# Another order of the work in a decoder's second half: scan, cross-attention and feed-forward in each turn, and where chunk 0 of the scan is prepared

### What does this kernel compute?

```python
x = _layernorm(x + _L0_attn_ref(x, ...))        # gated linear attention and a GELU feed-forward
x = _layernorm(x + _L0_xattn_ref(x, ctx, ctx))  # cross-attention, 16 heads, 77 keys
x = _layernorm(x + _L0_ffn_ref(x, ...))         # 8 experts, one for each token (top 1)
x = _layernorm(x + _L1_attn_ref(x, ...))        # Mamba block, below
x = _layernorm(x + _L1_xattn_ref(x, ctx, ctx))  # cross-attention as above, with biases
x = _layernorm(x + _L1_ffn_ref(x, ...))         # feed-forward, below

def _L1_attn_ref(x, ...):                       # 512 channels, 16 states each
    x_branch, z_branch = jnp.split(x @ in_proj_w.T, 2, axis=-1)
    x_conv = jax.nn.silu(conv4(x_branch))       # causal, 4 taps, one filter for each channel
    dt_lr, B_ssm, C_ssm = jnp.split(x_conv @ x_proj_w.T, [16, 32], axis=-1)
    dt = jax.nn.softplus(dt_lr @ dt_proj_w.T + dt_proj_b)
    # h = exp(dt * A) * h + dt * u * B ;  y = sum over the 16 states of h * C, + u * D
    y = _selective_scan(x_conv, dt, A, B_ssm, C_ssm, D_param)
    return (y * jax.nn.silu(z_branch)) @ out_proj_w.T

def _L1_ffn_ref(x, ...):
    h = silu(tlin(x, w1)) * tlin(x, w2)         # 256 -> 1024
    h = gelu(tlin(h, h1))                       # 1024 -> 1024
    h = gelu(tlin(h, h2))                       # 1024 -> 1024
    return tlin(h, w3)                          # 1024 -> 256
```

### What does the change do?

The change moves work in each engine's program and in the plan of the ring; no operation is added or taken out.

- In a turn, TensorE does the gate projection `z0` first, then the scan's output `mo`, then `c0`; between the scores of the first tile and their transposition (`turn_pe`) there are two 1024-wide products (`c2`, `c3`) where there was one, and between those of the second tile `d0` and `d1` where there was `d0`; `fo` of the feed-forward comes behind the transposition `xT2`.
- VectorE, ScalarE and GpSimd have their pieces of the scan and of the other blocks put in an order to suit; the states are cut at other places.
- Between the halves, the convolution of chunk 0 stands ahead of `rows_of`, `x_proj` takes the bank that the ring had there, and `dt_proj` and the softplus stand ahead of the query and the softmax.
- In SyncE's queue the B and C rows of chunk 0 are asked for earlier among the tiles of the pairs, and three of the weights later.

```diff
@@ -686,21 +686,21 @@
                                                 h0=KH // MPB, gelu=4, y2=1), lb, M.r, 1)
             NP = KH // MPB
 
-            pre_ring = make_ring("first", [("xd", "dve", 1), ("dt0", "act", 1), ("dt1", "act", 1), ("left out", None, 1)], 0, turns=1)
+            pre_ring = make_ring("first", [("left out", None, 1), ("dt0", "act", 1), ("dt1", "act", 1), ("left out", None, 1)], 0, turns=1)
 
             def body_ring(tag, base, turns, after, prev, states, nxt):
 
                 p, s, n = ("act" if prev else None), ("act" if states else None), ("act" if nxt else None)
-                plan = [("c0", p, 1), ("mo", "dve", 1), ("c1", p, 1), ("z0", s, 1), ("xTq", "act", 1), ("z1", s, 1), ("xq", "act", 1),
-                        ("c2", p, 1), ("s0_0", "dve", 2), ("s0_1", "dve", 2), ("xTm", n, 1), ("c3", p, 1), ("x0", n, 1)]
-                plan += [(f"pT0_{g}", "act", 1) for g in range(3)] + [("x1", n, 1), ("pv0", "act", 1), ("s1_0", "dve", 2), ("s1_1", "dve", 2)]
-                plan += [("d0", p, 1)]
-                plan += [(f"pT1_{g}", "act", 1) for g in range(3)] + [("d1", p, 1), ("pv1", "act", 1), ("ao", "dve", 1), ("d2", p, 1), ("d3", p, 1)]
-                plan += [("xd", n and "dve", 1), ("fo", p and "dve", 1), ("dt0", n, 1), ("dt1", n, 1), ("xT2", "act", 1),
-                         ("left out", None, 1)]
-                for j in range(NP):
-                    plan += [(f"a{j}", "act", 1), (f"b{j}", "dve", 1)]
-                return make_ring(tag, plan + [("left out", None, 1)], 4, RING, base, turns, after)
+                left = [("left out", None, 1)]
+                plan = [("z0", s, 1), ("mo", "dve", 1), ("c0", p, 1), ("xTq", "act", 1), ("z1", s, 1), ("xq", "act", 1), ("c1", p, 1)] + left
+                plan += [("s0_0", "dve", 2), ("s0_1", "dve", 2), ("xTm", n, 1), ("c2", p, 1), ("x0", n, 1), ("c3", p, 1)]
+                plan += [(f"pT0_{g}", "act", 1) for g in range(3)] + [("x1", n, 1), ("pv0", "act", 1)] + left
+                plan += [("s1_0", "dve", 2), ("s1_1", "dve", 2), ("d0", p, 1), ("d1", p, 1)]
+                plan += [(f"pT1_{g}", "act", 1) for g in range(3)] + [("d2", p, 1), ("pv1", "act", 1), ("ao", "dve", 1), ("xd", n and "dve", 1)]
+                plan += [("d3", p, 1), ("dt0", n, 1), ("dt1", n, 1), ("xT2", "act", 1), ("fo", p and "dve", 1)]
+                up = [(f"{g}{j}", r, 1) for j in range(NP) for g, r in (("a", "act"), ("b", "dve"))]
+                plan += up[:3] + left + up[3:7] + left + up[7:] + left * 2
+                return make_ring(tag, plan, 4, RING, base, turns, after)
 
             ring_1 = body_ring("turn_1", 0, 1, ring_tail, False, True, True)
             ring_loop = body_ring("turns", 1, NCH - 3, ring_1, True, True, True)
@@ -893,10 +893,10 @@
                         if hidden:
                             slices("f_h1", range(2 * k - 6, 2 * k - 4))
 
+                    bc_spread(it, NST // 2 - 1)
                     b = it // CPB + BATCH if isinstance(it, int) else sp.snap(it // CPB + BATCH)
                     SY["oaT"].wait(sp, c, 1)
                     load_kv(sp, b, s_kv_b)
-                    bc_spread(it, NST // 2 - 1)
                     if hidden:
                         slices("f_h2", range(0, 4))
                     if nxt:
@@ -914,30 +914,33 @@
                 pos_in(1)
                 bc_first(0)
                 bc_spread(0, 1)
-                for n in ("x1_Wq", "m_out", "x1_Wo", "f_w1", "f_w2"):
+                for n in ("x1_Wq", "m_out"):
                     weight(n)
                 keep_pos(NCH - 1)
                 bc_spread(0, 2)
+                bc_spread(0, 3)
                 Q = PAIRS
                 table_made(1)
                 tiles_in(Q + 0)
                 tiles_in(Q + 1)
-                bc_spread(0, 3)
+                bc_spread(0, 4)
                 tiles_in(Q + 2)
                 tiles_in(Q + 3)
-                bc_spread(0, 4)
                 load_kv(sp, BATCH, s_kv_b)
+                bc_spread(0, 5)
                 tiles_out(Q + 0)
                 tiles_in(Q + 4)
-                bc_spread(0, 5)
+                weight("x1_Wo")
+                bc_spread(0, 6)
                 tiles_out(Q + 1)
                 tiles_in(Q + 5)
+                weight("f_w1")
                 tiles_out(Q + 2)
                 tiles_in(Q + 6)
-                bc_spread(0, 6)
+                bc_spread(0, 7)
                 tiles_out(Q + 3)
                 tiles_in(Q + 7)
-                bc_spread(0, 7)
+                weight("f_w2")
                 tiles_out(Q + 4)
                 tiles_out(Q + 5)
                 bc_first(1)
...
@@ -1358,12 +1358,12 @@
                     for q in pairs[1:2]:
                         pair_moments(q, "1", c, True)
                         pair_norm(q, "1")
+                    if not nxt:
+                        scan_setup()
+                        conv(0, ring_e7, c)
                     rows_of(c)
                     for q in pairs[2:3]:
                         pair_hidden(q, "2", c)
-                    if not nxt:
-                        scan_setup()
-                        conv(0, ring_e7, c)
                     ffn_out(it)
                     for q in pairs[3:4]:
                         pair_hidden(q, "3", c)
@@ -1526,62 +1526,55 @@
...
                 c = NCH - 1
-                rows_kept(0, pre_ring, 0)
+                rows_kept(0, ring_e7, c - 1)
                 X.centre_dve(dve, c, 0, 0)
                 X.centre_dve(dve, c, 0, 1)
                 X.centre_dve(dve, c, 1, 0)
                 X.centre_dve(dve, c, 1, 1)
+                step_sizes(0)
+                weighted()
                 X.sums_dve(dve, c, 0, 0)
                 X.sums_dve(dve, c, 0, 1)
-                step_sizes(0)
-                weighted()
                 X.sums_dve(dve, c, 1, 0)
                 X.sums_dve(dve, c, 1, 1)
                 states(0, range(0, 2))
@@ -1917,102 +1910,102 @@
...
                 c = NCH - 1
                 X.transpose_act(act, c, "xTq")
+                steps_in(0, pre_ring, 0)
                 X.query_act(act, c)
-                steps_in(0, pre_ring, 0)
+                steps_out(0)
                 X.exp_act(act, c, 0, 0)
                 X.exp_act(act, c, 0, 1)
-                steps_out(0)
                 X.exp_act(act, c, 1, 0)
                 X.exp_act(act, c, 1, 1)
                 act.wait_ge(s_setup_b, 1)
@@ -2340,9 +2333,7 @@
                         ring.full.by(last)
 
                 turn(NCH - 1, False, [], ring_e, PAIRS - 1)
-                ring_e7.finish(pe)
                 X.ring = ring_tail
-                ring_tail.start(pe)
 
                 SM, SY = M.s, Y.s
 
@@ -2386,9 +2377,9 @@
                 def mlp_begin(c):
                     SY["xn"].wait(pe, c, 1)
                     Y.transpose_pe(pe, c, "xT2", y_1)
+
+                def gate_up(c, js):
                     SY["xT"].wait(pe, c, 2)
-
-                def gate_up(c, js):
                     for j in js:
                         Y.product(pe, c, f"a{j}", wb["f_w1"], j, Y.xT, KD)
                         Y.product(pe, c, f"b{j}", wb["f_w2"], j, Y.xT, KD)
@@ -2410,27 +2401,27 @@
 
                 def turn(it, prev=True, scan=True, nxt=True):
                     c = it - 1
+                    if scan:
+                        inner(it, Y.ring, c, "z", KI // MPB, [0])
+                    scan_out(c)
                     if prev:
                         hidden1(c - 1, c, 0)
-                    scan_out(c)
-                    if prev:
-                        hidden1(c - 1, c, 1)
-                    if scan:
-                        inner(it, Y.ring, c, "z", KI // MPB, [0])
                     cross_begin_1(c)
                     if scan:
                         inner(it, Y.ring, c, "z", KI // MPB, [1])
                     query_1(c)
                     if prev:
-                        hidden1(c - 1, c, 2)
+                        hidden1(c - 1, c, 1)
                     keys_wait(c)
                     Y.scores_pe(pe, c, 0)
                     if nxt:
                         scan_begin(it + 1, Y.ring, c)
                     if prev:
+                        hidden1(c - 1, c, 2)
+                    if nxt:
+                        inner(it + 1, Y.ring, c, "x", 0, [0])
+                    if prev:
                         hidden1(c - 1, c, 3)
-                    if nxt:
-                        inner(it + 1, Y.ring, c, "x", 0, [0])
                     Y.turn_pe(pe, c, 0)
                     if nxt:
                         inner(it + 1, Y.ring, c, "x", 0, [1])
@@ -2438,32 +2429,34 @@
                     Y.scores_pe(pe, c, 1)
                     if prev:
                         hidden2(c - 1, c, 0)
+                        hidden2(c - 1, c, 1)
                     Y.turn_pe(pe, c, 1)
                     if prev:
-                        hidden2(c - 1, c, 1)
+                        hidden2(c - 1, c, 2)
```

(113 more changed lines are left out.)

7 lines of the change are left out of this document (4 added, 3 removed).

### What did one profiled run look like?

How to read it: one execution, slowest core, us unless ns; L and a number is a source line. 1 busy time by engine, 2 the same in 40 slices (tenths; PEclk the granted TensorE clock), 3 DMA queues, 4 the chain that set the end, 5 groups by cost and what they waited for, 6 DMA issues and landing times. The chain is left out here.

```text
span 1852.4 us, 24695 instructions
## 1 busy us (share of the span) xinstructions
PE 1571.0 (85%) x7408; PEld 1324.4 (71%) x7408; DVE 1149.6 (62%) x2108; ACT 841.3 (45%) x1694; POOL 864.4 (47%) x638
## 2 busy tenths in 40 slices
PE   6999999989898766535689979989889899799987
PEld 5888888878787555424577867867777778677876
DVE  3466465464646576788777887786876778752210
ACT  2343334343443444444646656556556556442321
POOL 1112112112122266487796686776876856850000
PEclk9999999999999976777899999989999999899999
DMA  6502202232310325323411211211102112110000
GB/s 248 216 10 63 60 8 63 60 100 43 87 19 20 95 65 159 103 65 119 156 52 26 53 45 28 56 28 49 45 20 53 45 31 48 40 21 1 1 6 6
DMA packets 81594, 111.82 MB, mean 60 GB/s; under 512 B 39597, under 2 KB 53217, under 8 KB 78321
## 3 DMA queue, kind: packets, MB, share of 16 engines
q1 hardware_dynamic: 78352, 95.14, 18.7%
q10 hardware_dynamic: 864, 9.47, 1.2%
q0 software_dynamic: 2304, 6.32, 1.2%
HBM read 82.65 MB, written 28.25 MB: 60 GB/s over the span
## 5 line engine op out<-in xcount | busy, mean ns | idle before, releaser
L301 PE MATMUL psum<-h,sb_f_h 128*128 128x256 f32 x2048 | 460.1, 384 | 23.1 <-ACT h L1905 10.1
L301 PEld LDWEIGHTS psum<-h,sb_f_h 128*128 128x128 f32 x2048 | 393.0, 193 | 84.7 <-DVE xmlp_p L405 10.3
L1100 POOL TENSOR_TENSOR hc<-hs,cs 128x1024 f32<-128x1024 f32 x128 | 302.0, 2359 | 185.1 <-DVE hs L1457 171.7
L1457 DVE TENSOR_TENSOR_SCAN hs<-hs,h_carry,psum 128x256 f32<-128x256 f32 x512 | 340.5, 727 | 30.5 <-ACT hs L1867 16.2
L1105 POOL TENSOR_TENSOR y<-y,hc 128x1024 f32<-128x1024 f32 x128 | 305.2, 2385 | 26.9 <-issue 26.9
L1867 ACT ACTIVATE hs<-dt,sb_v_alog 128x256 f32<-128x256 f32 x512 | 216.3, 496 | 17.3 <-POOL hc L1100 7.2
L1452 DVE TENSOR_TENSOR psum<-psum,bs 128x1024 f32<-128x1024 f32 x128 | 156.8, 1225 | 53.6 <-DMA bs<-bc_dram 44.4
L1898 ACT ACTIVATE h<-psum,sb_v_s 128x256 f32<-128x256 f32 x128 | 53.7, 470 | 255.6 <-PE psum L301 254.9
L301 PE MATMUL psum<-xmlp_xT,sb_f_w 128*128 128x256 f32 x512 | 124.2, 407 | 10.4 <-ACTq L290 8.2
L301 PEld LDWEIGHTS psum<-xmlp_xT,sb_f_w 128*128 128x128 f32 x512 | 104.6, 206 | 28.8 <-ACT xmlp_xT L284 7.2
L353 PE MATMUL psum<-ident,xmlp_p 128*128 128x128 f32 (+1 forms) x160 | 33.8, 362 | 61.4 <-POOL xmlp_p L433 61.0
(11 more groups left out here) (262 smaller groups left out, 2898.6 us busy)
## 6 DMA issues: line engine op xcount, KB each, us to landing
bs<-bc_dram SPq DMA_DIRECT2D x64, 256.0 KB, 3.5
cs<-bc_dram SPq DMA_DIRECT2D x64, 256.0 KB, 4.2
we<-in_e_W SPq DMA_DIRECT2D x32, 384.0 KB, 3.7
rows_dram<-we ACTq DMA_DIRECT2D x6, 1542.0 KB, 11.2
rows_dram<-we SPq DMA_DIRECT2D x8, 1156.5 KB, 7.8
sb_f_h<-in_f_h SPq DMA_DIRECT2D x16, 512.0 KB, 6.8
xg<-rows_dram SPq DMA_DIRECT2D x32, 128.5 KB, 3.0
rows_dram<-xo SPq DMA_DIRECT2D x32, 128.0 KB, 2.5
```

The lines of the kernel that those rows point to most:

```text
L301: last = pe.matmul(ps[:, j * CH:(j + 1) * CH], w[:, k, m * P:(m + 1) * P], rhs[:, k, :], start=k == 0, stop=k == kt - 1)
L1100: SM["hc"].by(pool.tensor_tensor(out=hc[:], in0=hs[:, n % HS], in1=cs[:, k % 2, n % 2].unsqueeze(1).to_broadcast([P, KI, CH]), op=ALU.mult))
L1457: ins = dve.tensor_tensor_scan(h[:, j, :], h[:, j, :], b_n[:, j, :], h_carry[:, j, n:n + 1], ALU.mult, ALU.add)
```

### How long did it take before?

| what | value |
|---|---|
| median of 3 runs | 1854.01 us (1852.38 to 1854.16) |
| the profiled execution | 1854.11 us, span 1852.4 us |
| busy share of the span | PE 85%, PEld 71%, DVE 62%, POOL 47%, ACT 45% |
| 930 to 1530 us: PE busy in each 150 us | 137.58, 132.62, 132.89, 136.57 us |
| 930 to 1530 us: DVE busy in each 150 us | 119.54, 114.05, 119.41, 111.89 us |
| 740 to 880 us, in three stretches (50, 40, 50 us): PE busy | 26.61, 16.34, 24.58 us |
| the same: DVE busy | 36.98, 33.62, 42.05 us |
| the same: PE's granted clock | 0.75, 0.70, 0.73 |

### What did the forecast say?

TensorE was taken to set the pace in the turns, VectorE between the halves. Terms of 25 us (turns) plus 5 and 7 us (between the halves) made 37 us, so 1817 us; range 1785 to 1848 us.

### Did it help?

The edit saved 2.5% of the run time.

The kernel after takes 1806.2 us (median, 1805.84 to 1808.05) beside 1853.2 us before: a ratio of 0.9749, 95% interval 0.9732 to 0.9766, 47 us faster. The profiled execution took 1806.29 us, its span is 1804.6 us.

A forecast was written before the change was run, and what follows sets the result against it.

The forecast's parts named there:

- Both softmax waits close: In the turns, TensorE's waits for GpSimd's softmax scaling, 45.0 us from 950 us on, should close; 35 us expected to go.
- About 10 us come back: In the turns, about 10 us of new waits: the scan's norm and the transposition before the last products, both covered by less.
- The term of 25 us for the turns: TensorE's net gain in the turns: 35 us of softmax waits gone, less about 10 us coming back.
- A second product in each gap closes it: Between scores and transposition of each tile, a second 7.07 us product, twice as long as either wait (3.51 and 3.09 us).
- 5 + 7 us between the halves: Between the halves: chunk 0's scan some 5 us earlier; 7 us, half of two B-row waits (5.70, 8.09 us), saved.
- The strongest way to a slower kernel: `z0` opens 5 us in each of seven turns, softmax gaps move, pair tiles add 10 us net: about 1865 us; slower 0.16.

### Why was the prediction right, and which of its steps were wrong?

The forecast was 1817 us, 37 us faster; 1806.2 us were measured, 47 us faster. The direction held. The parts of the sum did not: the turns gave about twice their term and the stretch between the halves next to nothing, and that the total came near is in part luck, as the two errors stand against each other.

**Main cause.** In the second half TensorE sets the pace, and each turn became 8.4 us shorter (126.20 to 117.75 us, turns 3 to 6). Over turns 3 to 7 the span fell by 42.1 us: 18.0 us less idle time of TensorE and 24.1 us less busy time for the same matmuls, as its granted clock rose from 0.95 to 0.99. Two waits of 3.5 and 3.1 us a turn for the softmax had cost twice, once as waits and once as slow matmuls behind them: the product `x1` took 3.53 us behind the wait where its twin `x0`, the other half of the scan's input projection, took 1.89 us ahead of it (granted clock 0.68 in the 5.3 us behind the wait, 1.00 in the 8.8 us ahead of it). With the first wait of the old kernel filled by 3.45 us of useless matmuls a turn, `x1` took 1.89 us and the kernel became faster, 0.9949 of its time (0.9931 to 0.9968).
**"Both softmax waits close" was right.** TensorE's wait for the scaled softmax fell from 45.0 to 2.8 us in all, 42 us where 35 were expected. **"About 10 us come back" was too low, and named other places.** Waits opened for a bank of the scores (16.5 us in all), for banks of the gate products (10.6 us) and for the scan's gate (7.3 us). The scan's norm, which the forecast named, costs 2.6 us, and the transposition before the last products, which it also named, lost its wait (8.5 to 1.0 us), as `fo` now stands behind it. From 950 us on TensorE's idle time fell by 23.9 us, so some 18 us came back, and the net is close to the 25 us of the term: 7 us more went and 8 us more came back than forecast.

**The term of 25 us for the turns was mis-sized.** The turns gave 48.5 us (turns 1 to 7 together): 23.6 us of TensorE's idle time, about the term, and 24.9 us of its busy time. The step that failed counted waits alone and took the matmuls' durations as fixed; the clock is the missing term, and the trace of the kernel before had it, in the 3.53 beside the 1.89 us.

**"A second product in each gap closes it" was only part of the mechanism.** The second products alone, in TensorE's order of before, left the turn at 126.2 us (1.0036 of before): the scores came early, VectorE was still at a state of the scan, and the next user of the bank waited 6.47 us. The new kernel without the second products took 10.8 us a turn more; of the three waits that opened there one, of 2.60 us, was the softmax's. With the order of VectorE, GpSimd and ScalarE between them the second products gave 3.5 us, the new start 1.4 more, and the new end, with `x_proj` ahead of the last hidden product, `fo` behind the transposition and the last B rows asked for earlier, 3.5 more (one execution each for the two steps between). That the end matters was missed altogether.

**"5 + 7 us between the halves" was wrong.** That stretch gave 0.65 us in the traces, and the kernel with the old stretch and the new turns took 0.9760 of before where the new kernel takes 0.9749. The convolution did fill VectorE's wait for the rank (9.80 to 2.18 us), yet the scan of chunk 0 started at 652.50 us against 652.33 before. VectorE waited instead for the last product of layer 0's feed-forward (6.44 us, before none) and for the scores (8.81 us, before 6.50). The attention's transposition, ahead of the softmax that the scan follows, started at 630.3 us, before at 630.2, and with the step sizes put first the scores even came 1.4 us later. The waits for B rows fell by about 11 us, and VectorE waited 9.5 us for the first pair instead. Its rows were asked for 5.3 us later: SyncE waited 4.0 us, before 0.7, until GpSimd's write of these rows had landed, which took 7.8 and 7.5 us with four transfers of B and C rows issued ahead of it and 4.5 and 4.7 us with two. The forecast counted half of such a gain; nearly all of it went.

**The strongest way to a slower kernel did not come.** It had `z0`, with 1.89 us, open 5 us at the start of each turn. The scan's output waits 1.2 us there; with the old start the turn was 0.9 us longer, not shorter. Its price does not follow from its terms either: 5 us in seven turns and 10 us for the pairs are 45 us, which makes 1899 us and not 1865.

What stays open: turn 2 gained 1.7 us where the later turns gained 8.4, and in both traces its first product starts as a late weight lands; no run moved that load. How the 3.5 us of the end divide between its three moves and the plan of the gate products' banks, which changed with them, was not taken apart, nor was it shown by itself that the transfers put ahead delay the pair rows.

### What carries over to other kernels?

When TensorE sets the pace, cost a wait with the matmuls behind it: compare the same product's duration ahead of the wait and behind it. Here, products moved into a gap helped only when the engines that feed and empty their banks came in a matching order (126.2 against 122.7 us a turn), so reorder all engines together. Before transfers are put ahead, look at what else must land at that time: here the B rows came earlier and the pair rows later, and the gain went from one to the other.

### What was not expected of the hardware?

Useless matmuls in a wait made the kernel faster, by 0.5%. And with TensorE's idle time in a turn unchanged (12.21 and 12.31 us), cutting it into pieces of at most 2.1 us gave back 3.7 us of busy time. Short waits are not always free, and their length does not decide it alone: in turns 2 to 6 of the new kernel the same two products stood behind a wait of 2.1 us each time and took 15.77, 14.08, 15.77, 14.08 and 15.77 us. In turn 4 the granted clock was 0.76 in the first 7.1 us behind that wait, in turn 3 it was 1.00 over all 14.0 us.
